# A joint table's copy of x in 25 pieces spread over three phases, and 16 groups that gather its second table apart

### What is the reference?

```python
def layer0(x, edge_index, W, b, prelu_a):
    loop = jnp.arange(N)
    src = jnp.concatenate([edge_index[0], loop])
    dst = jnp.concatenate([edge_index[1], loop])
    deg = segment_sum(ones_like(dst), dst, N)
    dinv = where(deg > 0, rsqrt(deg), 0.0)
    norm = dinv[src] * dinv[dst]
    agg = segment_sum((x @ W)[src] * norm[:, None], dst, N) + b
    return where(agg >= 0, agg, prelu_a * agg)
h = jnp.maximum(_layernorm(x), 0.0)
x = x + layer0(h, edge_index, ...)
...   # three more layers, untouched
```

### What does the change do?

The copy of `x` is made in 25 pieces of 2,000 rows (1.0 MB): 2 by ACT in `phase_prep`, 12 by SP in `phase_hist` before each of its stores of `XD`, and 11 by SP in the first rounds of `phase_first`. The two floats of `R` are now copied from `R` in DRAM into `XR`, two pieces of 2,000 rows a round in the first 13 rounds of `phase_first`, in place of the two stores from SBUF at the end of `phase_hist`. Rounds 4 to 15 gather the row of `x` and the two floats of `R` apart (4 more gathers a round); rounds from 16 on use `XR`. The unrolled head of SP, POOL and DVE in `phase_first` is longer (depth 10).

```diff
-PIECES = 8
+PIECES = 25
+EARLY = 2
+NR = 16
@@ phase_prep, ACT
-        for i in range(PIECES):
-            o = slice(i * (N // PIECES), (i + 1) * (N // PIECES))
-            act.dma_start(T["XR"][o, 0:D], a["x"][o, :]).then_inc(kp.s_copied, 16)
+        for i in range(EARLY):
+            act.dma_start(piece(T["XR"], i)[:, 0:D], piece(a["x"], i)).then_inc(kp.s_copied, 16)
         act.wait_ge(s_f, 11)
         act.activation(v[:, 1, :, :], v[:, 2, :, :], ACT.Sqrt).then_inc(s_act, 1)
@@ new
+def piece(table, i):
+
+    return table[i * (N // PIECES):(i + 1) * (N // PIECES), :]
@@ phase_hist, SP
         for j in range(NX):
+            i = EARLY + j
+            sp.dma_start(piece(T["XR"], i)[:, 0:128], piece(a["x"], i)).then_inc(kp.s_copied, 16)
             keep(j)
         sp.wait_ge(s_d, 19)
         sp.dma_start(T["R"][0:MAIN, :].rearrange("(p r) c -> p r c", p=128), RT[:, 0:NF, :]).then_inc(s_st, 16)
         sp.dma_start(T["R"][MAIN:N, :], RT[0:TAIL, NF, :]).then_inc(s_st, 16)
-        sp.dma_start(T["XR"][0:MAIN, 128:XR].rearrange("(p r) c -> p r c", p=128), RT[:, 0:NF, :]).then_inc(kp.s_joined, 16)
-        sp.dma_start(T["XR"][MAIN:N, 128:XR], RT[0:TAIL, NF, :]).then_inc(kp.s_joined, 16)
@@ phase_first, SP, end of body(t)
-        steps(sp, NGE, 3, 2, body)
+            late = PIECES - EARLY - NX
+            if before(t, late):
+                i = EARLY + NX + t
+                sp.dma_start(piece(T["XR"], i)[:, 0:D], piece(a["x"], i)).then_inc(kp.s_copied, 16)
+            if before(t, 13):
+                for i in range(2 * t, min(2 * t + 2, PIECES)):
+                    sp.dma_start(piece(T["XR"], i)[:, D:XR], piece(T["R"], i)).then_inc(kp.s_joined, 16)
+
+        steps(sp, NGE, 10, 2, body)
@@ phase_first, POOL
-            if before(t, 4):
+            if not before(t, 4):
+                gate(kp, pool, e_m, (t - 3) * GT)
+            if before(t, NR):
                 gather_rows(pool, Xs[u], T["R"], irs[u], s_rows[u], D, XR)
-                if t == 3:
-                    gate(kp, pool, kp.s_copied, 16 * PIECES)
-                    gate(kp, pool, kp.s_joined, 32)
-                return
-            gate(kp, pool, e_m, (t - 3) * GT)
-            gather_rows(pool, Xs[u], T["XR"], irs[u], s_rows[u], 0, XR)
-            if u:
+                if t >= 4:
+                    gather_rows(pool, Xs[u], a["x"], irs[u], s_rows[u])
+            else:
+                gather_rows(pool, Xs[u], T["XR"], irs[u], s_rows[u], 0, XR)
+            if u and not before(t, 4):
                 gate(kp, pool, e_x1, t - 3)
                 gather_rows(pool, Xd[u], a["x"], ird[u], s_rows[u])
-
-        steps(pool, NGE, 1, 0, body)
+            if known(t) and t == NR - 1:
+                gate(kp, pool, kp.s_copied, 16 * PIECES)
+                gate(kp, pool, kp.s_joined, 16 * PIECES)
+
+        steps(pool, NGE, 10, 0, body)
```

More of the change, by code:

```diff
@@ L705, in phase_first, with gathers @@
     Qe = sb("qe", [128, GT, RW])
+    def gathers(t):
+        own, table = t < 4 or t % 4 > 0, t < NR
+        return 1 + own + table
     psT = [m.ps(f"t{i}", [128, 512]) for i in range(2)]
@@ L725, in phase_first @@
     e_s1, s_own = m.ring("e_x1_stored", 2), sem("own_loaded")
[L727 to L730, removed]
+    gathered, _ = kp.counts(0, 0)
+    for t in range(NGE):
+        kp.gathered[t % 4] += 16 * GT * gathers(t)
     block = m.ctx.enter_context(nc.Block())
@@ L749, in complete @@
     def complete(t, u):
+        if known(t):
+            return 16 * GT * sum(gathers(i) for i in range(u, t + 1, 4))
         if u:
-            return landed(t, u, 4, 2 * GT) + 16 * GT
-        return landed(t, 0, 4, GT) + 32 * GT
+            return landed(t, u, 4, 2 * GT) + 16 * GT * (NR // 4)
+        return landed(t, 0, 4, GT) + 16 * GT * (NR // 4 + 1)
     @block.sync
@@ L927, in body @@
             dense_prelu(t - 1, (u - 1) % 4)
-        steps(dve, NGE, 3, 3, body)
+        steps(dve, NGE, 10, 3, body)
     @block.scalar
```

### What does the profiler show before the change?

How to read it: one execution, slowest core, us unless ns; L and a number is a source line. 1 busy time by engine, 2 the same in 40 slices (tenths; PEclk the granted TensorE clock), 3 DMA queues, 4 the chain that set the end, 5 groups by cost and what they waited for, 6 DMA issues and landing times. The chain is left out here.

```text
span 2770.1 us, 49833 instructions
## 1 busy us (share of the span) xinstructions
PE 1925.7 (70%) x9815; PEld 1288.5 (47%) x9815; DVE 2050.0 (74%) x8546; ACT 1780.6 (64%) x4330; POOL 1287.5 (46%) x1261
## 2 busy tenths in 40 slices
PE   0024067877877567674888489956666499999996
PEld 0011045555555355554888444423333255555553
DVE  1047089999999689996888578768888577777774
ACT  0035089999999667776999334379999344444442
POOL 2036056666666377745777000000000377777774
PEclk9998589899899789997999699989999799999998
DMA  6765957777777478885666254279999534444441
GB/s 138 149 149 79 26 167 220 216 223 220 221 220 222 141 189 230 241 222 142 197 197 200 57 145 127 83 209 306 307 306 300 161 98 105 111 113 112 111 116 33
DMA packets 567092, 471.66 MB, mean 170 GB/s; under 512 B 102883, under 2 KB 463458, under 8 KB 566944
## 3 DMA queue, kind: packets, MB, share of 16 engines
q1 hardware_dynamic: 456320, 370.14, 49.7%
q0 software_dynamic: 58304, 74.07, 11.1%
q10 hardware_dynamic: 52320, 25.61, 4.5%
HBM read 288.46 MB, written 210.63 MB: 180 GB/s over the span
## 5 line engine op out<-in xcount | busy, mean ns | idle before, releaser
L2334 POOL DMA_INDIRECT mlp_bx<-t_X,k_bslot x2 | 2.0, 1023 | 611.8 <-POOLq L2599 611.5
L2352 POOL DMA_INDIRECT out_dram<-mlp_ou,mlp_iro x200 | 226.0, 1130 | 98.0 <-issue 97.7
L506 POOL DMA_INDIRECT second_xs<-t_X,second_irs x200 | 206.5, 1032 | 101.2 <-issue 60.1
L506 POOL DMA_INDIRECT a_xd<-in_x_dram,a_ird x152 | 170.4, 1121 | 137.9 <-DVE first_xo L924 102.0
L506 POOL DMA_INDIRECT project_xs<-t_X,project_irs x200 | 199.6, 998 | 64.4 <-issue 62.9
L2345 POOL DMA_INDIRECT mlp_xs<-t_X,mlp_irs x200 | 200.6, 1003 | 61.9 <-issue 58.7
L506 POOL DMA_INDIRECT a_xs<-t_XR,a_irs x184 | 192.4, 1046 | 76.4 <-issue 51.2
L2393 DVE TENSOR_TENSOR_SCAN mlp_ms<-mlp_fm,mlp_ms,mlp_mm 128x500 f32<-128x500 f32 x98 | 123.5, 1260 | 115.2 <-ACT mlp_mm L2469 112.3
L2469 ACT ACTIVATE mlp_mm<-mlp_ps_m,mlp_bn 128x500 f32<-128x500 f32 x100 | 67.7, 677 | 192.2 <-PE mlp_ps_m L2528 192.2
L2528 PE MATMUL mlp_ps_m<-mlp_e,mlp_wn 128*128 128x504 f32 x400 | 185.4, 586 | 0.0
L2219 PE MATMUL x_ps_o<-x_ht,x_wd 128*128 128x512 f32 (+1 forms) x198 | 116.9, 674 | 96.4 <-DVE x_ht L2119 80.3
(11 more groups left out here) (400 smaller groups left out, 6401.4 us busy)
## 6 DMA issues: line engine op xcount, KB each, us to landing
t_X<-first_x SPq DMA_DIRECT2D x194, 256.0 KB, 2.8
t_XR<-in_x_dram ACTq DMA_DIRECT2D x8, 3125.0 KB
first_x<-in_x_dram SPq DMA_DIRECT2D x97, 256.0 KB
project_x<-t_X SPq DMA_DIRECT2D x97, 256.0 KB, 3.2
x_x<-t_X SPq DMA_DIRECT2D x97, 256.0 KB, 4.3
t_X<-x_x SPq DMA_DIRECT2D x97, 256.0 KB, 3.6
out_dram<-x_ou SPq DMA_DIRECT2D x97, 256.0 KB
t_G<-second_g SPq DMA_DIRECT2D x50, 267.8 KB
```

The source lines that it names most:

```text
L506: pool.indirect_dma_start(dst[:, q, lo:hi], None, table, bass.IndirectOffsetOnAxis(ap=idx[:, q:q + 1], axis=0)).then_inc(s_rows, 16)
L2352: pool.indirect_dma_start(out, bass.IndirectOffsetOnAxis(ap=iro[s][:, q:q + 1], axis=0), OU[s][:, q, :], None, bounds_check=N - 1, oob_is_ ...
```

### How long did it take before?

| | before |
|---|---|
| median of 3 runs | 2778.69 us (2775.8 to 2780.24) |
| the profiled execution | 2771.7 us, span 2770.1 us |
| busy over the span | PE 70%, DVE 74%, ACT 64%, POOL 46% |
| moved by DMA | 471.66 MB, 567092 packets, mean 170 GB/s |
| TensorE's granted clock, mean | 0.912 of full speed |

### What did the forecast say?

Two stretches ahead of the first phase, ACT's copies before its square root and SyncE's joint-table store, were taken as the bound; -214 us before it and +110 us in it gave 2675, lowered to 2665 us for overlap, range 2600 to 2730.

### Faster or slower?

The edit saved 3.8% of the run time.

The changed kernel takes 2669.41 us (median of 8 runs, 2666.66 to 2676.68) against 2776.89 us for the kernel before on the same chips: ratio 0.9621, 95% interval 0.9608 to 0.9634, or 107.5 us less.

A forecast was written before the change was run, and what follows sets the result against it.

The forecast's parts named there:

- Preparation 148 us shorter.: Preparation: with two pieces of the copy on ACT, it should end near 31 us instead of 179 us, -148 us.
- The store of 8-byte elements at the end of the histogram, 79 us off the path.: End of the histogram: the 78.8 us store into the joint table leaves the path to the first phase, -79 us.
- SyncE's histogram 97 us instead of 84, so `R` is late by 13 us.: Histogram: twelve pieces of 6.4 us plus perhaps 20 us for stores, with table R queued behind, +13 us.
- 214 us were forecast: Start of the first phase: some 214 us earlier, from -148, -79 and +13 us.
- Rounds of 21.3 us by the sum of regular traffic 8.6, a piece 6.4 and two joining copies 6.3 us.: First phase, queue that loads x: rounds with a piece and two joining copies take 21.3 us instead of about 11.8.
- 110 us given back in the first phase.: First phase: +9.5 us in eleven rounds and +3 us in two, +110 us in all.
- The price of 9.5 us: First phase: added time in each of the eleven rounds that get a piece and joining copies, +9.5 us.
- POOL's extra gathers 40 us, mostly hidden.: First phase: twelve gathers, 16.2 us a round, in nine rounds: +40 us, at the same time as the copies, so mostly hidden.
- The rival that the joining copies, DRAM to DRAM, might take three times the store's time: First phase: joining copies take 19 us a round, later loads wait, another 165 us, 2830 us; chance of slower 0.04.

### Why was the prediction right?

The main cause of the 107.5 us is the end of one wait in preparation. In the kernel before, ACT issued the whole 25.6 MB copy of `x` ahead of a square root; it was held at the issues for 159.33 us, and DVE stood idle 148.96 us for the square root. With two pieces on ACT the square root starts at 21.07 instead of 169.66 us and DVE waits 0.55 us. It is the placing and not the size of the pieces: with the copy only cut in 25 and left in its place the kernel took 2793.41 us, 16 us more than the kernel before. With the copy of `x` alone put back into preparation, and all else as changed, the kernel took 0.9866 of the time before in place of 0.9621: some 68 us of the 107.5 hang on this one move, after what the moved pieces cost in the rounds. The long store of `R` into the joint table was the second wait that the change removed, and that brought little: with it put back the first phase started 65.5 us later than in the change but was 58.2 us shorter, and the ratio was 0.966.

The prediction was 2665 us with a range of 2600 to 2730; measured were 2669.41 us. Its terms:

- **Preparation 148 us shorter.** Right for the square root (148.6 us), over-sized by 9 us for the phase. The histogram's first ACT operation starts 138.7 us earlier: a wait of 11.6 us (1.8 us before) for the last transpose of the weights, whose loads SyncE issues while ACT's two pieces move, has come up behind it.
- **The store of 8-byte elements at the end of the histogram, 79 us off the path.** Over-sized by 16 us. With the store moved away and the copy of `x` left in preparation, the first phase started 63.1 us earlier. The 78.8 us from issue to landing had hidden what is needed without it, the landing of the table `R` and the turn to the next phase, some 12 us from the end of DVE's work on `R` (262.2 us) to the first load (274.4 us).
- **SyncE's histogram 97 us instead of 84, so `R` is late by 13 us.** Right: SyncE issued its 12 pieces and 12 stores from 40.7 to 140.7 us, and `R` went out 16.5 us after DVE had it. The start of the first phase is 188.0 us earlier in all, where 214 us were forecast.
- **Rounds of 21.3 us by the sum of regular traffic 8.6, a piece 6.4 and two joining copies 6.3 us.** The period is 21.3 us over eight rounds, and the mechanism is the one that was named: SyncE's queue, which also loads `x`, was hardly ever at rest (its issues filled 180 of 192 us and it waited for other engines 2.9 us) and DVE waited 90.9 us for loads of `x`. That the sum fits to a tenth is partly luck. The 8.6 us were read from a DMA busy share, and the runs show that this share is no measure of work (0.73 and 1.18 at the same rate). The 6.4 us took ACT's hold for seven of the eight copies as the time of all eight; at the 150 GB/s of that stretch a piece takes 6.8 us. And the cost of the copies does not add one by one, which the prediction left unsaid: with the joining copies alone beside the apart gathers the first phase took 636.2 us, with the pieces alone 641.0, with the gathers alone 636.6, with all 699.2 us. POOL's gathers, 16.2 us in three rounds of four, leave room for either and not for both: with the joining copies alone POOL was at its gathers for 119 of 121 us, with both kinds it waited 53 of 170 us for other engines. Moving the eleven late pieces to rounds without joining copies, same bytes, took the first phase from 725.4 to 671.6 us.
- **110 us given back in the first phase.** Over-sized: 86.7 us. The price of 9.5 us was right in the full rounds (21.3 to 11.9 us), but not in the first ones: while the pipeline fills, the first four rounds grew by 13.8 us in all (first load to the load of round 4: 39.1 us before, 52.9 us after) where four times 9.5 us were counted.
- **POOL's extra gathers 40 us, mostly hidden.** Alone, with the longer unrolled heads, they cost 24.1 us in the first phase and 31 us of the whole time (2808.15 against 2777.24 us). In the change they are hidden behind the 21 us rounds, as POOL's 53 us of waiting show.

Two over-sized terms, 26 us too much gained ahead of the first phase and 23 us too much given back in it, nearly cancel. That the total came out so close is therefore luck; the mechanisms were right, and two of their sizes were not.

The rival that the joining copies, DRAM to DRAM, might take three times the store's time is answered: two of them fit in a round of 15.0 us beside the regular traffic. What stays open is why both kinds together do not fit: the order in SyncE's one queue, or a limit behind it that small and large packets share. With the joining copies issued by ACT instead, DVE's waits for loads of `x` fell from 90.9 to 17.4 us and the period to 18.4 us, but ACT was then held 51.9 us at the issues. The ratio to the kernel before was again 0.9621, but on another chip: one kernel that ran on that chip and on a third had ratios 0.5% apart, and rounds of 13.4 and 15.2 us. The DMA share and the rate don't settle it: rounds with pieces alone reached 259 GB/s at a share of 1.09, the rounds with both only 175 GB/s at 0.94.

### What carries over to other kernels?

A large copy that nobody needs soon must not be issued ahead of work on the same engine: the wait shows as a long issue and as idle time of the engine behind, and cutting the copy smaller does not help, placing it does. When background transfers are spread over a pipelined loop, each round has so much room; find the engine that sets its length and fill no round beyond that room: the same bytes took 54 us less of the phase over twenty-four rounds, one kind at a time, than over thirteen, eleven of them with both kinds. Whether the single kind or the thinner spread did it was not run. A store's time from issue to landing is not what its removal gives: look at what comes next on the path without it, and at what its replacement costs later. Here a store of 78.8 us gave 63.1 us at the start of the next phase by its removal. With its replacement in the same rounds as the pieces of `x`, all but some 7 us of the earlier start went back.

### What did the runs show of the hardware?

- The DMA engines' busy share is no measure of work. A copy from DRAM to DRAM in rows of 512 bytes moved 150 GB/s at a share of 0.73 in DMAs of 6,250 rows, and 148 GB/s at 1.18 in DMAs of 2,000 rows, and took 174.26 instead of 159.33 us of its issuer's time. The Trainium skill, DMA: Bandwidth & Descriptors, section "Why a DMA increments its semaphore by 16 and not by 1", says that a DMA goes to the largest number of engines, up to 16, that divides its slowest dimension, 10 and 16 here; the two shares, which stand as 0.62 to 1, agree.
- The store of 50,000 elements of 8 bytes from SBUF took 78.8 us from issue to landing, 1.6 ns an element, for 0.4 MB in all. At the 150 GB/s of the copy of `x` an estimate for 12 MB is about as long.
- The kernel before itself took 2777, 2752 and 2780 us on three chips. Ratios do not remove the whole of such a difference: one changed kernel took 0.9578 of the time before on the second chip and 0.9525 on the third, and its rounds with joining copies 13.4 and 15.2 us.
